# Twelve-part issue of the first experts' weights, and a reordered start of the second layer, in a two-layer transformer kernel

### What does this kernel compute?

```python
def L0_xattn(Q, K, V):                       # K = V = ctx
    s = sigmoid(einsum('bdn,bdm->bnm', Q, K) / sqrt(128))
    return einsum('bvn,bnm->bvm', V, s)

def L0_ffn(x):                               # 2048 tokens, 32 experts and 32 empty ones, top 8
    scores = softmax(x @ w_cls.T)
    idx = top_k(scores + bias, 8)
    w = 1.5 * scores[idx] / sum(scores[idx])
    # up to 256 tokens per expert: silu(x @ gate) * (x @ up) @ w_down, weighted and added per token
    return routed * (1 + weight given to empty experts)

def L1_xattn(q, k, v):                       # 16 heads of 32, causal mask, softmax
    ...

def L1_ffn(x):                               # weights quantised to three levels by groups of 64
    gate, up = split(x @ ternary(w_gate_up).T)
    h = silu(gate) * up
    return rms_norm(h) @ ternary(w_proj).T   # hidden 2048

x = x + L0_xattn(layernorm(x), ctx, ctx)
x = x + L0_ffn(layernorm(x))
x = x + L1_xattn(layernorm(x), ctx, ctx)
x = x + L1_ffn(layernorm(x))
```

### Which lines change?

- `load_first` issued its twelve loads or pairs of loads in one go at step 12 of stage A; it now issues one of twelve parts at each of the steps 2 to 13.
- After the last expert, TensorE runs 28 more matmuls that nobody reads. At the start of stage cd its run of such matmuls goes from 36 to 24, and the one at place 29 from 16 to 10.
- At the start of stage cd SyncE waits for the scatter-adds first, and issues the first buffer's row of a sequence ahead of that sequence's keys and context.
- GpSimd's casts of the first two pairs of weights move from places 5 to 10 (before the first roots and masks) to places 20 to 25 (after the masks of the first two sequences).

```diff
--- before.py
+++ after.py
@@ -233,8 +233,8 @@
                 for p, i in steps(sp):
                     if there(p, i + UNROLL):
                         load(p, i + UNROLL)
-                    elif i == 0:
-                        load_first(g, sp)
+                    if 2 <= UNROLL * p + i < 14:
+                        load_first(g, sp, UNROLL * p + i - 2)
 
                     sp.dma_start(g.sums[1][bass.ts(UNROLL * p + i, P), :], zero_rows[:]).then_inc(sums_set, 16)
                     if there(p, i + 2):
@@ -658,14 +658,17 @@
     sp.dma_start(dst, src).then_inc(g.raw_in[slot], 16)
 
 
-def load_first(g, sp):
-
-    for j in range(UNROLL):
+def load_first(g, sp, part):
+
+    j = part // 3
+    if part % 3 == 0:
         load_gate_up(g, sp, 0, j)
+    elif part % 3 == 1:
         load_down(g, sp, 0, j)
-        if j < 2:
-            load_tile(g, sp, 0, j, 0)
-            load_tile(g, sp, 0, 2 * j, 1)
+    elif j < 2:
+        load_tile(g, sp, 0, j, 0)
+    else:
+        load_tile(g, sp, 0, 2 * (j - 2), 1)
 
 
 def stage_b(nc, g, wgu_d, wdn_d, fgu_d, fpr_d):
@@ -953,6 +956,8 @@
                     for t in tiles_turned(p, i):
                         turn_tile(t)
                     down(p, i, both(pe, p, i))
+                for _ in range(28):
+                    nc.tensor.matmul(g.psum[:, 0, 0:P], g.ident[:], g.ident[:], start=True, stop=True)
 
             @block.vector
             def _(dve):
@@ -1006,6 +1011,7 @@
 PERIOD = 12
 EARLY = (10, 14, 30)
 FRONT = 21
+WIDEN = 20
 FIRST = 37
 ROWS, CTXS, KEYS, XROWS = 4, 4, 3, 8
 
@@ -1106,8 +1112,9 @@
             return [b for b in range(B) if start(b) + offset == place]
 
         def widened_at(place):
-            n = place - (EARLY[0] - 5) if place < FIRST - 13 else place - (FIRST - 13)
-            if (n < 2 * STEP) != (place < FIRST - 13):
+            two_done = WIDEN + 2 * STEP
+            n = place - WIDEN if place < two_done else place - (FIRST - 13)
+            if (n < 2 * STEP) != (place < two_done):
                 return None
             return (n // STEP, n % STEP) if 0 <= n < STEP * NP else None
 
@@ -1154,13 +1161,13 @@
                         sp.dma_start(gu_bf[q % 2][:, k], g.gate_up_q[:, first:first + PAIR]).then_inc(w_in[q % 2], 16)
                     sp.dma_start(pr_bf[q % 2][:], g.proj_q[:, PAIR * q:PAIR * (q + 1)]).then_inc(w_in[q % 2], 16)
 
+                for s in range(2):
+                    sp.wait_ge(g.added[s], 16 * g.NH * E // 2)
                 for b in range(2):
+                    load_sum(sp, b, 0)
                     load_keys(b)
                     load_ctx(b)
-                for s in range(2):
-                    sp.wait_ge(g.added[s], 16 * g.NH * E // 2)
-                for b in range(3):
-                    load_sum(sp, b, 0)
+                load_sum(sp, 2, 0)
                 for q in range(2):
                     load_weights(q)
                 load_keys(2)
@@ -1413,7 +1420,7 @@
                         nc.tensor.matmul(g.psum[:, bank, 0:P], g.ident[:], g.ident[:], start=True, stop=True)
 
                 pe.wait_ge(set_up, 1)
-                keep_warm(36, 7)
+                keep_warm(24, 7)
                 for place in PLACES:
                     if place == EARLY[0] + 2:
                         keep_warm(2, 7)
@@ -1424,7 +1431,7 @@
                         keep_warm(2, 3)
                     if place == EARLY[1] + 15:
                         pe.wait_ge(XT_done[0], 1)
-                        keep_warm(16, 3)
+                        keep_warm(10, 3)
                     s = pair_at(place, 0)
                     if s is not None:
                         gates(s)
```

### Where does the old version spend its time?

The page is one execution under the profiler, slowest core; times in us unless marked ns, Lnnn a source line. Parts: engine busy times, 40 slices in busy tenths (PEclk is TensorE's granted clock), DMA queues, the critical chain, the costliest instruction groups (busy, mean ns, idle before and its releaser), DMA issues.

```text
span 1015.0 us, 19504 instructions
## 1 busy us (share of the span) xinstructions
PE 912.1 (90%) x6573; PEld 768.4 (76%) x6573; DVE 726.0 (72%) x1634; ACT 518.2 (51%) x1319; POOL 293.9 (29%) x305
## 2 busy tenths in 40 slices
PE   7899995269889998995689999999999999999997
PEld 3455553267778776883688999999999999999996
DVE  3688886667888888873367778777687776777644
ACT  3555553346765767572245555544455544555222
POOL 1101011036776767654426111111011111011000
PEclk9999998589999999998789999999999999999999
DMA  3554558149999989992606003020020301100000
GB/s 127 170 177 138 170 187 301 38 139 261 329 311 290 318 278 331 322 243 57 224 12 230 11 1 105 2 104 2 2 104 2 105 1 48 58 1 22 2 21 21
DMA packets 89881, 133.57 MB, mean 132 GB/s; under 512 B 19542, under 2 KB 31894, under 8 KB 89776
## 3 DMA queue, kind: packets, MB, share of 16 engines
q1 hardware_dynamic: 74688, 121.35, 35.0%
q0 software_dynamic: 14336, 10.05, 5.0%
q10 hardware_dynamic: 752, 0.80, 0.2%
HBM read 112.39 MB, written 44.34 MB: 154 GB/s over the span
## 4 chain that ended last, share of the span: by engine, by line
PE 49%; ACT 1%; DVE 1%; DMA 1%; SPq 0%; POOL 0%; issue 0%; DVEq 0%; ACTq 0%
PE psum L1377 24%; PE psum L1406 12%; PE psum L1361 5%; PE psum L1352 3%; PE psum L1342 2%; PE psum L1317 1%; PE psum L1413 1%; DMA pr_bf<-proj_q 1%; PE psum L1457 1%; ACT att L1249 0%; ACT d_work L1255 0%; SPq L1123 0%; ACT att L1255 0%; ACT d_work L1249 0%; DVE c_xn L107 0%
## 5 line engine op out<-in xcount | busy, mean ns | idle before, releaser
L914 PE MATMUL psum<-xT,w_gu 128*128 128x128 f32 x1216 | 144.9, 279 | 8.0 <-issue 6.3
L914 PEld LDWEIGHTS psum<-xT,w_gu 128*128 128x128 f32 x1216 | 140.2, 194 | 12.7 <-issue 12.3
L1377 PE MATMUL psum<-XT,w_up 128*128 128x256 f32 x1024 | 136.6, 287 | 0.0
L1377 PE MATMUL psum<-XT,w_gate 128*128 128x256 f32 x1024 | 135.2, 285 | 0.0
L1377 PEld LDWEIGHTS psum<-XT,w_gate 128*128 128x128 f32 x1024 | 129.1, 191 | 3.0
L1377 PEld LDWEIGHTS psum<-XT,w_up 128*128 128x128 f32 x1024 | 127.0, 192 | 0.0
L818 POOL DMA_INDIRECT sums<-y,token_of x64 | 106.3, 1661 | 66.6 <-ACT y L881 34.1
L1271 ACT ACTIVATE d_gate<-psum 128x512 f32<-128x512 f32 x64 | 38.2, 597 | 144.2 <-PE psum L1377 144.2
L1406 PE MATMUL psum<-w_proj,d_h_lo 128*128 128x512 f32 x256 | 104.4, 408 | 0.4 <-DVE d_h_lo L1541 0.4
L1406 PE MATMUL psum<-w_proj,d_h_hi 128*128 128x512 f32 x256 | 100.7, 393 | 0.0
L1255 ACT ACTIVATE att<-att,att_neg_max 128x128 f32<-128x128 f32 x240 | 93.1, 393 | 0.0
(11 more groups left out here) (167 smaller groups left out, 1812.6 us busy)
## 6 DMA issues: line engine op xcount, KB each, us to landing
w_gu<-in_L_ffn_w_gate_up SPq DMA_DIRECT2D x32, 1024.0 KB, 10.0
w_dn<-in_L_ffn_w_down SPq DMA_DIRECT2D x32, 512.0 KB, 7.0
q_raw<-in_L_ffn_w_gate_up SPq DMA_DIRECT2D x32, 256.0 KB, 6.3
X<-in_x SPq DMA_DIRECT2D x16, 256.0 KB, 2.9
ctx<-in_ctx SPq DMA_DIRECT2D x16, 256.0 KB, 3.5
keys<-vT SPq DMA_DIRECT2D x16, 256.0 KB, 2.0
routed_input<-xr SPq DMA_DIRECT2D x16, 256.0 KB, 2.0
sums<-X SPq DMA_DIRECT2D x16, 256.0 KB, 2.5
```

Of the source, the lines that this page charges most:

```text
L914: last = nc.tensor.matmul(bank[:, f, n * P:(n + 1) * P], w_gu[j % 4][:, c, (f0 + f) * P:(f0 + f + 1) * P], xT[j % 2][:, c, n * P:(n + 1) * ...
L1377: last = nc.tensor.matmul(bank[:, j, :], w[:, PAIR * p + j, c, :], x[:, c, :], start=(c == 0 and k == 0), stop=(c == NC - 1 and k == 1))
```

### How long did it take before?

| what | before |
|---|---|
| device time, median of 3 (lowest, highest) | 1018.75 us (1014.62, 1020.44) |
| the profiled execution's own time | 1016.74 us |
| span in the profile | 1015.0 us |
| TensorE busy | 912.1 us (90%) |
| VectorE busy | 726.0 us (72%) |
| ScalarE busy | 518.2 us (51%) |
| GpSimd busy | 293.9 us (29%) |
| mean granted TensorE clock | 0.966 |

### What happened to the run time?

The edit saved 1.6% of the run time.

The changed kernel takes 1002.16 us (median; 1000.74 to 1004.22), the kernel before 1019.11 us in the same comparison: a ratio of 0.9843, 95% interval 0.9807 to 0.9878. That is 17.0 us less by the medians. The ratio rests on the means, 1018.32 and 1002.32 us, which lie 16.0 us apart; its interval stands for 12.4 to 19.7 us.

The account below looks back on a forecast made before the run. The prediction put waits at two seams on the critical path, TensorE then running without gaps to the end; 3.8 + 2.1 + 4.9 + 2.3 = 13.1 us, nearly all on the path, took 1018.75 to 1006.0 us, range 1001.0 to 1012.5.

Parts of the forecast that it names:

- The burst of weight loads: End of layer one's attention and routing: spreading the loads over twelve steps removes VectorE's whole 3.84 us store wait.
- The first row sent ahead: Start of the second layer: SyncE sending the first row of sums before keys and context gains about 2.1 us.
- The root behind the casts: Second layer's start: moving GpSimd's casts cuts VectorE's wait for the root by about 4.4 us, the normalisation perhaps 0.5 us.
- The unread matmuls ahead of the gates: Second layer, before the gates: 20 warming matmuls take 3.9 us where 32 took 6.18 us; 2.3 us could go.
- The 28 matmuls at the experts' end: End of the expert stage: the 28 dummies run while TensorE waits anyway.
- The six moved casts fitting behind the masks: Second layer: six casts of about 1.0 us should fit where GpSimd is idle, well ahead of the first gate matmuls.
- The forecast's way to a slower time: Shorter warm-up leaves the clock low, doubling the first 25 us of gate and up matmuls: about 1030 us.

### Why the prediction held, and where its steps were off

The forecast was a gain of 13.1 us and a time of 1006.0 us; the kernel gained 17.0 us and came to 1002.16. The main cause of the 17.0 us is that the casts of the first weights no longer stand in front of the first root of the second layer. GpSimd takes its instructions in program order; before, it waited for three loads of 256 KB of weights and then cast three tiles, until 494.26 us, before it computed a root whose input had been there since 489.82. With the casts put back and all else as changed, the kernel took 1014.0 us in place of 1002.2, and its opening (the second layer's stage up to its first gate matmuls) 56.2 us, as long as before the change (55.5 us); it takes 42.7 us in the changed kernel.

**The burst of weight loads, forecast at 3.84 us: held.** The wait for the store of a weight row vanished, the kernel gained 3.9 us at that point, and with the burst back alone it took 1006.0 us, 3.8 us more. The twelve parts cost nothing where they went: the DMA share of the first 140 us rose from 0.46 to 0.61, and TensorE was busy for 122.2 us of them in both traces.

**The first row sent ahead, forecast at 2.1 us: mis-sized; the first addition came 4.75 us earlier.** The forecast counted only the earlier issue of SyncE's row, 2.0 us by the traces, and left out its time on the way: it landed 6.7 us after its issue before and 3.2 us after it now, since the 1 MB of keys and context no longer goes ahead of it. (Four loads of 256 KB take 2.7 us at the 386 GB/s of the burst seen earlier in this kernel, an estimate.) Of these 5.5 us the chain gained 4.75, because the wait now ends with the second buffer's row, which ScalarE sends and which lands 3.9 us after its issue. With the old order of loads alone put back, the row took 5.8 us to land and the first addition came 7.62 us after the stage's start in place of 4.00, so the order is worth 3.6 us there. The Trainium skill, "DMA: Bandwidth & Descriptors", section "Queues, rings and completion order", has it that each DMA engine takes the descriptors of one issuing engine's ring in order; the trace agrees, with 3.2 us to landing at the head of SyncE's loads and 6.7 us behind four of them.

**The root behind the casts, forecast at 4.4 us and 0.5 us: held in the trace, but the terms are no separate gains.** The wait went from 5.01 to 0.69 us, the normalisation from 1.25 to 0.55 us. The forecast listed the row and the casts as two gains side by side. They are two gates in series, with the opening run of unread matmuls as a third, and TensorE starts at the last of them. Sending the rows early, alone on the kernel before, gave nothing (ratio 1.0002, interval 0.9974 to 1.0029); moving the casts alone gave 4.9 us, and then the late row and the run of 72 unread matmuls stood next. Undone one at a time in the changed kernel, casts, row order and unread matmuls cost 11.9, 7.3 and 5.1 us, 24.3 us in all, where the opening became only 12.9 us shorter. The sum came out because all three were opened together, and what is left of them meets within 0.2 us: the opening run ends at 484.09, the normalised row at 483.94.

**The unread matmuls ahead of the gates, forecast at 2.3 us for the shorter run: 1.85 us, and a term left out.** The shorter run ahead of the gates took 4.33 us and not 3.9. The forecast had nothing for the clock at the opening. Before, TensorE stood idle for 7.26 us, and then transposed at 1.11 us per four and scored at 2.09 us per 32 matmuls, the rate of the lower level, 1.2 GHz (granted clock 0.50 from 495 to 505 us); after, with no gap, the same work took 0.66 and 1.17 us. With the old order of loads alone put back, TensorE stood idle for 5.15 us, the low rate was back (1.11 and 2.09 us), and the stretch from there to the gates took 39.0 us in place of 35.4. The 28 matmuls at the experts' end did run in time in which TensorE waits, as forecast: before, it stood idle for 9.09 us there; now they end 2.87 us ahead of the next stage's first.

**The six moved casts fitting behind the masks: nearly.** Four of them ran where GpSimd was idle; the last two followed the next root, and one ran beside a normalisation on the path, which took 1.23 us in place of 0.55.

**The forecast's way to a slower time, a low clock through the gate and up matmuls after the shorter run, did not occur.** The first 16 gate matmuls took 2.17 us before and after, with ten calls ahead of them in place of 16.

The forecast was too low by 3.6 us on the traces' count: 2.65 us by the row, 1.3 us by the clock and the balance around it, 0.2 us by burst, root and normalisation, and 0.45 us the other way by the unread matmuls. It was not saved by errors that cancel, but its range, 5.0 us to the faster side, had to take in the row's time on the way and the clock, which it had put at nothing.

What stays open: how much the 28 matmuls at the experts' end do by themselves. They were only undone together with the two shorter runs (5.1 us lost), and the unread matmuls were not changed alone on the kernel before.

### What carries over to other kernels?

An engine that takes its instructions in program order, as GpSimd does here, turns the first slow operand in its list into a wait for everything behind it: put what the critical path needs ahead of what waits for a large load, and send the small load that starts the chain ahead of those that are needed later. When several gates stand in front of one start, take the time of each from the start of the stage, and expect nothing from opening any but the last; opened together they gave their common distance here (12.9 us), and undone one by one they seemed to be worth twice as much (24.3 us). When the idle gap in front of TensorE closed here, the slow work behind it went too (1.11 to 0.66 us, 2.09 to 1.17 us); look for such work in the rows and put it into the sum.

### What did the runs show of the hardware that was not expected?

**A normalisation that starts just after a GpSimd cast takes over twice as long.** One that began 0.06 to 0.10 us after a cast of 128x1024 took 1.23 to 1.25 us, in every one of the study's eight traces; with no cast running it took 0.55. The Trainium skill, "SBUF — State Buffer", section "Who interferes with whom", says of a VectorE instruction in one of its two-port modes, which a `tensor_scalar` such as this one can enter, that it contends with GpSimd: the one that issues first holds the shared ports for its whole instruction and the other waits. The trace agrees in direction: in the changed kernel such a normalisation ended 0.28 us after the cast (507.94 against 507.66), less than the 0.55 us that it takes alone. One that began 0.73 us into a cast took only 0.59 us, and the next cast 1.24 us in place of 1.04. No run shows which mode the normalisation is in.

**The opening run of 48 unread matmuls varied from one execution to the next.** It took 7.25 us in two profiles and 5.62 us in two others, behind the same 28 matmuls and the same idle stretch of 2.87 to 2.93 us; the granted clock over the first 7.2 us of the run was 0.76 in both of the former and 1.00 in both of the latter. So the 28 matmuls do not settle at which rate the next stage opens. In the changed kernel's profile it was the slower of the two, and it cost next to nothing: the run ended 0.15 us after the normalised row.
